# Attention loop of a graph kernel: folding one tile later and behind the projection, node statistics and masks regrouped

## The edit

On TensorE the folding `km` works on the tile of step `s - 8`, not `s - 7`, and stands behind the projection, not behind the attention sums. On VectorE a step now begins with the type masks `hm` (tile `s - 5`, not `s - 4`), the statistics of node pair `s - 1` (not `s`) and the residual sum of node pair `s - 6` (not `s - 5`); behind these come the wait for `cp` and `gb`, the relation masks `kvm`, the node passes, the statistics' combination, and `prod` as the last operation. ScalarE copies the message at the end of its step. The tile `hs` has three buffers, not two. GpSimd takes node pair `s - 7` in its addition, not `s - 6`.

```diff
@@ -792,10 +792,11 @@
             lp = lambda n, shape, dt: ctx.enter_context(nc.psum_tensor(f"att_{n}", shape, dt))
             ls, clear = phase_sems("att_")
             RX, RM, RN, RO, RB = 6, 4, 6, 5, 6
+            HS = 3
             xsd = lb("xsd", [P, RX, 2, RW], F32)
             hh = lb("hh", [P, 2, 2, D], F32)
             OTHERS = TYPES - 1
-            hs = lb("hs", [P, 2, 2, P], F32)
+            hs = lb("hs", [P, HS, 2, P], F32)
             hm = lb("hm", [P, 2, 2, OTHERS, P], F32)
             typeb = lb("typeb", [P, 2, P], BF16)
             typesT = lb("typesT", [P, 4, P], BF16)
@@ -896,7 +897,7 @@
                             v = k % RX
                             pool.wait_ge(got[v], k // RX * 32 + 32)
                             pool.tensor_copy(ats[:, place_of(k)], xsd[:, v, :, C_SO:C_IDX + 1]).then_inc(ats_ready, 1)
-                        u = s - 6
+                        u = s - 7
                         if on(u):
                             g, j0 = u // 2, u % 2 * 2
                             js = slice(j0, j0 + len(tiles_of(u)))
@@ -1019,12 +1020,6 @@
                             for e in range(2):
                                 nc.scalar.activation(hh[:, w, e], xsd[:, v, e, 0:D], ACT.Relu, bias=xsd[:, v, e, C_NMR:C_NMR + 1],
                                                      scale=xsd[:, v, e, C_RSTD:C_RSTD + 1]).then_inc(h_ready, 1)
-                        k = s - 8
-                        if on(k):
-                            n = place_of(k)
-                            act.wait_ge(km_ready, k + 1)
-                            act.wait_ge(prod_ready, k + 1)
-                            nc.scalar.activation(msg_all[:, n * P:(n + 1) * P], msgp, ACT.Copy).then_inc(msg_done, 1)
                         k = s - 6
                         if on(k):
                             act.wait_ge(proj_ready, k + 1)
@@ -1038,10 +1033,10 @@
                         if on(k):
                             act.wait_ge(h_seen, k + 1)
                             act.wait_ge(types_seen, min(s - 1, ET))
-                            if k >= 2:
-                                act.wait_ge(hm_ready, k - 1)
-                                act.wait_ge(proj_ready, k - 1)
-                            nc.scalar.activation(hs[:, k % 2], hT, ACT.Copy).then_inc(hs_ready, 1)
+                            if k >= HS:
+                                act.wait_ge(hm_ready, k - HS + 1)
+                                act.wait_ge(proj_ready, k - HS + 1)
+                            nc.scalar.activation(hs[:, k % HS], hT, ACT.Copy).then_inc(hs_ready, 1)
                         k = s - 2
                         if on(k):
                             act.wait_ge(types_seen, k + 1)
@@ -1058,6 +1053,12 @@
                                 m = nc.scalar.activation(nx1[g % RB][:, j], nx1[g % RB][:, j], ACT.Identity, bias=nnm[g % 2][:, j:j + 1],
                                                          scale=nrs[g % 2][:, j:j + 1])
                             m.then_inc(y_done, 1)
+                        k = s - 8
+                        if on(k):
+                            n = place_of(k)
+                            act.wait_ge(km_ready, k + 1)
+                            act.wait_ge(prod_ready, k + 1)
+                            nc.scalar.activation(msg_all[:, n * P:(n + 1) * P], msgp, ACT.Copy).then_inc(msg_done, 1)
 
                 @block.tensor
                 def _(pe):
@@ -1098,17 +1099,27 @@
                                 pe.wait_ge(q_ready, k)
                                 pe.wait_ge(kvs_ready, k)
                             pe.wait_ge(hs_ready, k + 1)
-                            nc.tensor.matmul(qp, w_q[:, 0], hs[:, w, 1], start=True, stop=False)
+                            nc.tensor.matmul(qp, w_q[:, 0], hs[:, k % HS, 1], start=True, stop=False)
                             for t in range(1, TYPES):
                                 nc.tensor.matmul(qp, w_q[:, t], hm[:, w, 1, t - 1], start=False, stop=False)
                             for e in range(2):
-                                nc.tensor.matmul(kvc[:, e], w_kv[:, 0, e], hs[:, w, 0], start=False, stop=False)
+                                nc.tensor.matmul(kvc[:, e], w_kv[:, 0, e], hs[:, k % HS, 0], start=False, stop=False)
                                 for t in range(1, TYPES):
                                     nc.tensor.matmul(kvc[:, e], w_kv[:, t, e], hm[:, w, 0, t - 1], start=False, stop=False)
                             nc.tensor.matmul(qp, bias9[:, 2], typesT[:, k % 4], start=False, stop=False)
                             for e in range(2):
                                 m = nc.tensor.matmul(kvc[:, e], bias9[:, e], typesT[:, k % 4], start=False, stop=e == 1)
                             m.then_inc(proj_ready, 1)
+                        k = s - 8
+                        if on(k):
+                            w = k % 2
+                            pe.wait_ge(kvm_ready, k + 1)
+                            if k >= 1:
+                                pe.wait_ge(prod_ready, k)
+                                pe.wait_ge(msg_done, k)
+                            for i in range(BANDS):
+                                m = nc.tensor.matmul(km[i * BAND:(i + 1) * BAND, 0:2], fold[:], kvm[:, w, i], start=True, stop=True)
+                            m.then_inc(km_ready, 1)
                         k = s - 4
                         if on(k):
                             pe.wait_ge(h_ready, k * 2 + 2)
@@ -1141,16 +1152,6 @@
                                                          prod[:, (c * NB + BLOCKS.index(b)) % RP],
                                                          start=j == 0, stop=b + 1 == own.stop // HEADS)
                                 m.then_inc(att_ready, 1)
-                        k = s - 7
-                        if on(k):
-                            w = k % 2
-                            pe.wait_ge(kvm_ready, k + 1)
-                            if k >= 1:
-                                pe.wait_ge(prod_ready, k)
-                                pe.wait_ge(msg_done, k)
-                            for i in range(BANDS):
-                                m = nc.tensor.matmul(km[i * BAND:(i + 1) * BAND, 0:2], fold[:], kvm[:, w, i], start=True, stop=True)
-                            m.then_inc(km_ready, 1)
                         k = s - 6
                         if on(k):
                             pe.wait_ge(kvs_ready, k + 1)
@@ -1203,6 +1204,27 @@
                     dve.memset(nmv[1][:], 1.0).then_inc(nst_done, 1)
                     sets[0] = 2
                     for s in range(STEPS):
+                        k = s - 5
+                        if on(k):
+                            w = k % 2
+                            dve.wait_ge(hs_ready, k + 1)
+                            dve.wait_ge(masks_in[k % RM], k // RM * 16 + 16)
+                            if k >= 2:
+                                dve.wait_ge(proj_ready, k - 1)
+                            dve.tensor_tensor(hm[:, w], hs[:, k % HS].rearrange("p e (o d) -> p e o d", o=1).to_broadcast([P, 2, OTHERS, P]),
+                                              mask_in_t[:, k % RM], ALU.mult).then_inc(hm_ready, 1)
+                        b = s - 1
+                        if on(b):
+                            dve.wait_ge(res_done, b + 1)
+                            if b >= 1:
+                                dve.wait_ge(mv1_done, b)
+                            at_b = moments(b, nx1[b // 2 % RB])
+                        u = s - 6
+                        if on(u):
+                            js = slice(u % 2 * 2, u % 2 * 2 + len(tiles_of(u)))
+                            x1 = nx1[u // 2 % RB][:, js]
+                            dve.wait_ge(x1_step, 2 * u + 2)
+                            dve.tensor_tensor(x1, x1, nxr[u // 2 % RN][:, js, 0:D], ALU.add).then_inc(x1_done, 1)
                         if on(s):
                             dve.wait_ge(c_ready, s + 1)
                         if on(s - 5):
@@ -1217,13 +1239,6 @@
                             dve.tensor_tensor(kvm[:, w], relp,
                                               rel_in[:, v, BLOCKS[k % RT]:BLOCKS[k % RT] + 1].rearrange("p (o q) e -> p o q e", o=1).to_broadcast([P, BANDS, 2, P]),
                                               ALU.mult).then_inc(kvm_ready, 1)
-                        k = s - 8
-                        if on(k):
-                            dve.wait_ge(km_ready, k + 1)
-                            dve.wait_ge(q_ready, k + 1)
-                            if k >= RP:
-                                dve.wait_ge(att_ready, sums_at(k - RP))
-                            dve.tensor_tensor(prod[:, k % RP], keyp, qT[:, k % 3], ALU.mult).then_inc(prod_ready, 1)
                         a = s
                         if on(a):
                             g, n = a // 2, len(tiles_of(a))
@@ -1235,34 +1250,26 @@
```

(34 more changed lines are left out.)

## The program it belongs to

```python
h = relu(layernorm(x))
k, q, v = type_proj(Wk, bk), type_proj(Wq, bq), type_proj(Wv, bv)   # by node type
for r in range(4):
    k_rot += where(edge_type == r, einsum('ehd,hdf->ehf', k[src], rel_att[r]), 0)
    msg   += where(edge_type == r, einsum('ehd,hdf->ehf', v[src], rel_msg[r]), 0)
att = (q[dst] * k_rot).sum(-1) * rel_pri[edge_type] / sqrt_dk
alpha = segment_softmax(att, dst)
aggr = segment_sum(msg * alpha, dst)                                # later stage
res = trans(gelu(aggr)) * a + h * (1 - a)
x = x + layernorm(res) * ln_g[node_type] + ln_b[node_type]
x = x + graphconv(graphconv(relu(layernorm(x))))
```

## The kernel as it stood

| | |
|---|---|
| time, median of 3 runs | 2280.26 us (2278.94 to 2280.28) |
| span of the profiled execution | 2490.6 us |
| busy over the whole span | PE 63%, PEld 47%, DVE 70%, ACT 47%, POOL 65% |
| 600 to 800 us: busy PE, PEld, DVE, ACT, POOL | 181.78, 148.32, 163.34, 150.61, 161.07 us of 200 |
| 600 to 800 us: granted TensorE clock | 1.00 |
| 600 to 800 us: DMA share, rate | 0.68, 164 GB/s |
| 600 to 1000 us: steps (count of `kvm`) | 84, so 4.76 us each |

### Its profile

The page is one execution under the profiler, slowest core; times in us unless marked ns, Lnnn a source line. Parts: engine busy times, 40 slices in busy tenths (PEclk is TensorE's granted clock), DMA queues, the critical chain, the costliest instruction groups (busy, mean ns, idle before and its releaser), DMA issues. The chain is left out here.

```text
span 2490.6 us, 51072 instructions
## 1 busy us (share of the span) xinstructions
PE 1575.9 (63%) x14080; PEld 1167.3 (47%) x14080; DVE 1737.1 (70%) x5827; ACT 1176.9 (47%) x3585; POOL 1623.9 (65%) x1813
## 2 busy tenths in 40 slices
PE   5810399889999999998719999524445276751100
PEld 1200277777777777777607777323434143430000
DVE  7999588888888888888688999646778266641110
ACT  6910377777777777777525666312333222210000
POOL 0058778878878877888406677566663666667774
PEclk9955699999999999999959999755555555555555
DMA  7469676666666666666414555333333344431110
GB/s 178 110 204 327 178 164 166 160 155 166 165 165 164 166 166 161 165 166 157 111 36 135 167 172 165 90 84 106 103 105 98 73 91 88 93 78 48 42 40 26
DMA packets 422980, 325.80 MB, mean 131 GB/s; under 512 B 70832, under 2 KB 377363, under 8 KB 419733
## 3 DMA queue, kind: packets, MB, share of 16 engines
q1 hardware_dynamic: 386480, 230.75, 34.0%
q0 software_dynamic: 31360, 63.55, 13.3%
q10 hardware_dynamic: 4882, 28.42, 2.9%
HBM read 193.31 MB, written 132.49 MB: 131 GB/s over the span
## 5 line engine op out<-in xcount | busy, mean ns | idle before, releaser
L891 POOL DMA_INDIRECT att_xsd<-xt,ends_i x392 | 421.8, 1076 | 95.5 <-issue 91.7
L1217 DVE TENSOR_TENSOR att_kvm<-att_rel,att_rel_in 128x1024 f32<-128x1024 f32 x196 | 239.9, 1224 | 166.5 <-PE att_rel L1091 142.5
L1891 PE MATMUL conv_pm<-w,conv_sT 128*128 128x128 f32 x392 | 154.7, 498 | 271.0 <-issue 244.7
L1905 DVE TENSOR_TENSOR_SCAN conv_sT<-keep,conv_sT,conv_pT 128x128 f32<-128x128 bf16 x195 | 92.7, 476 | 263.9 <-DMA t<-conv_res 167.8
L1854 POOL DMA_INDIRECT conv_row<-t,idx x196 | 185.8, 948 | 131.3 <-issue 51.1
L1725 POOL DMA_INDIRECT conv_row<-ta,idx x196 | 185.5, 947 | 124.2 <-PE conv_pT L1764 56.2
L1891 PEld LDWEIGHTS conv_pm<-w,conv_sT 128*128 128x128 f32 x392 | 98.6, 312 | 346.4 <-issue 303.3
L1107 PE MATMUL att_proj<-att_hm,w_kv 128*128 128x128 f32 x1568 | 240.4, 276 | 0.0
L1859 POOL DMA_INDIRECT out_dram<-conv_res,out_i x196 | 193.5, 987 | 59.7 <-issue 59.4
L906 POOL TENSOR_TENSOR att_not<-att_nx,rb_all 128x256 f32<-128x256 f32 x196 | 169.6, 865 | 87.9 <-DVE att_nx L1256 52.1
L1107 PEld LDWEIGHTS att_proj<-att_hm,w_kv 128*128 128x128 f32 x1568 | 208.1, 193 | 0.0
(11 more groups left out here) (273 smaller groups left out, 4905.9 us busy)
## 6 DMA issues: line engine op xcount, KB each, us to landing
xt<-xr ACTq DMA_DIRECT2D x23, 1173.0 KB
att_nxr<-xt SPq DMA_DIRECT2D x97, 262.0 KB
att_mask_in_t<-type_row SPq DMA_DIRECT2D x196, 128.0 KB
ta<-att_nx SPq DMA_DIRECT2D x97, 256.0 KB
out_dram<-att_not SPq DMA_DIRECT2D x97, 256.0 KB
xr<-in_x_dram SPq DMA_DIRECT2D x20, 1088.0 KB
xd_rows<-att_xsd SPq DMA_DIRECT2D x196, 65.5 KB
edge_xr<-xd_rows SPq DMA_DIRECT2D x28, 458.5 KB
```

The lines of the kernel that those rows point to most:

```text
L891: pool.indirect_dma_start(out=xsd[:, v, k, :], out_offset=None, in_=xt, in_offset=bass.IndirectOffsetOnAxis(ap=ends_i[:, n, k:k + 1], axis ...
L1217: dve.tensor_tensor(kvm[:, w], relp, rel_in[:, v, BLOCKS[k % RT]:BLOCKS[k % RT] + 1].rearrange("p (o q) e -> p o q e", o=1).to_broadcast([ ...
L1891: nc.tensor.matmul(pm[:, k % DEEP, 0:D], sT[:, k % R], w_2[:], start=True, stop=True).then_inc(m_ready, 1)
```

## Timing with the edit

Slower: a run takes 2.0% more time than it did.

The changed kernel takes 2325.99 us (2323.37 to 2327.02, 4 runs) against 2279.6 us of the kernel before beside it: the ratio is 1.0197, with a 95% interval of 1.0184 to 1.021. It is 46 us slower where 70 us less were forecast. Two slow executions, one of 6682.55 us of the kernel of the second experiment and one of 2315.69 us of the kernel before, say nothing of the kernels, and the ratios leave them out.

The account below looks back on a forecast made before the run. With VectorE's wait before kvm mostly gone, GpSimd was to bound the loop at 4.39 us a step: 0.37 x 196 = 73 us, less a little for waits of prod, gives 70 us gained. Predicted 2210 us, between 2168 and 2262.

Parts of the forecast that it names:

- The step length and the wait, from which the sum was built: Attention loop: a step takes 4.76 us, and VectorE idles 0.85 us a step before kvm, 71.4 us in 84 steps.
- The waits of over a microsecond beyond the end of the product they were put down to: VectorE before kvm: about 1.5 us every second step, reason unclear; if it stays, about 30 us are gained.
- TensorE and VectorE hand the tile `rel` to and fro, and an earlier release shortens the step: Attention loop: statistics and prod leave the stretch from kvm to the second node pass, so TensorE is released earlier.
- TensorE's floor: Attention loop: 4.21 us between relation products in short steps, nearly without idle; it would give 108 us.
- GpSimd's bound of 4.39 us a step: Attention loop: GpSimd has only 0.37 us of waits a step before its addition; without them 73 us are gained.
- The wait before the relation masks goes: VectorE before kvm: masks, statistics and residual sum fill the 0.85 us wait, which should mostly go.
- the folding no longer waits for `kvm`: TensorE's folding in the attention loop takes a tile masked a step earlier, so needs no kvm; no separate size given.
- "No work is removed", so the engines' floors stay: Attention loop: only which work fills the wait moves; floors taken were TensorE 4.21 us and GpSimd 4.39 us a step.
- A longer ring through the later statistics and `prod`: Attention loop: later statistics and prod waiting for folding behind projection add 0.1 us a step, 2300 us; slower 0.07.

Follow-up runs that it names:

- the second experiment: The changed kernel with TensorE's folding of tile s - 8 behind the transposes instead of behind the projection: 2299.2 us, ratio 1.0066.

## Looking back

### Why the prediction was wrong

The prediction said 2210 us and the kernel took 2326 us; the sign was wrong, not only the size. The main cause of the 46 us is TensorE's new order: with the folding between full-width products TensorE, which was already 98% busy in the attention loop, needs 81.4 ns of busy time per product instead of 78.8. The second cause is that VectorE's masks and residual sum now run beside GpSimd's addition and are slowed by it. The folding part of the change alone took the kernel from 2284.77 to 2316.36 us (+1.39%); the VectorE part alone took it from 2284.46 to 2296.93 us (+0.57%); both together +1.97%, which is their product.

- **The step length and the wait, from which the sum was built: the step that failed first.** The prediction took 4.76 us a step, and 0.85 us of VectorE's waiting before the relation masks, from a profile whose span was 210 us above the measured time. In an execution of 2278 us the same kernel has steps of 4.22 and 4.35 us, 4.31 us in the mean with the few long ones, and a wait of 0.31 us. The waits of over a microsecond beyond the end of the product they were put down to, which the prediction called unclear and nevertheless counted as gain in its sum, were not in the timed kernel.
- **TensorE and VectorE hand the tile `rel` to and fro, and an earlier release shortens the step: the mechanism was right, its worth was not.** In the undisturbed profile the relation product starts 0.15 us after VectorE's last read of the node operands in 134 of 138 steps without attention sums, so the hand-over did set these steps, at 4.22 us. The 4.21 us that the prediction took as TensorE's floor hold this wait. With the changed kernel's folding put next to the attention sums and GpSimd's addition cut to a quarter, such a step took 4.14 us, and one with attention sums 4.35 us as before. So this release could give about 0.08 us in 140 of the 195 steps, an estimate of 11 us, where 70 us were forecast.
- **GpSimd's bound of 4.39 us a step: wrong.** Undisturbed, the kernel before runs below it, at 4.31 us in the mean. Its addition took 729 ns there, not the 878 ns that the disturbed profile showed.
- **The wait before the relation masks goes: right, and worth nothing.** It fell from 29.2 us in 93 steps to 0.0. VectorE waited there for its turn in the hand-over, and time saved at that place was lost again in its longer masks and residual sum and in TensorE's longer list. That the folding no longer waits for `kvm` was right too, and small: these waits were 3.5 us in 400.
- **"No work is removed", so the engines' floors stay: wrong twice.** First, TensorE. Putting only the folding of the unchanged kernel between two transposes, with the same tile and all else alike, cost 0.61% (2284.46 to 2300.09 us). The weight tiles change shape from 128*128 to 128*32 and back once more a step, and the attention sums, also 128*32, lost the neighbour they shared a change with: a step with attention sums went from 4.35 to 4.59 us, one without from 4.22 to 4.25 us. These steps (0.24 x 55 + 0.03 x 140 us) make some 17 us, against 15.6 us measured. The Trainium skill states in "TensorEngine Tiling (Array Packing)", Key Properties, that a change of tiling mode drains TensorE; the trace agrees for these groups: in the changed kernel the full-width weight load behind the folding is 0.41 us late in every step (36.2 us in 88 steps), and the relation product's load behind the attention sums is late once more (0.20 us), where the kernel before has one such place in a step, ahead of the relation product. Second, VectorE. The masks and the residual sum have both inputs in SBUF, and in their new places they ran at the time of GpSimd's addition: 964 instead of 684 ns and 468 instead of 392 ns. With the addition cut to a quarter of its columns they took 710 and 409 ns. The Trainium skill states in "SBUF — State Buffer", SBUF: two separate sides, that such a VectorE operation and a GpSimd operation that reads SBUF exclude each other on a shared port; this too agrees, 0.69 us alone and 1.04 us with the addition beside it. In the changed kernel masks that started with 0.50 us of the addition left took 0.37 us longer, and additions that started with 0.65 us of the masks left took 1.24 us instead of 0.73: the later of the two waited for all but 0.10 to 0.14 us of the earlier.
- **A longer ring through the later statistics and `prod`, named as the way to a slower end, at 2300 us: there is a ring, but over another path, and it isn't the main cause.** `prod` didn't wait for the folding. With the folding ahead of the transposes, ScalarE's copy of them comes later, VectorE's masks wait for it (16.3 us in 87 steps) and TensorE's relation product in turn for VectorE (13.5 us). Breaking only this ring, by moving the masks behind the statistics, still left 2308.5 us, with TensorE 98% busy and 3% fewer products done than in the kernel before. What the ring costs by itself wasn't separated, since this move also shortened the masks, from 964 to 789 ns in the mean.
- **What accounts for the loss.** With the folding put behind the transposes and GpSimd's addition cut to a quarter, the changed kernel took 2279.69 us, 0.3% below the kernel before; the folding's new place also takes it out of the ring. Of the folding part's 31.6 us, 15.6 are shown for the break of the old neighbourhood alone. With the folding part alone, steps of 4.29 us, and 4.63 us with attention sums, instead of 4.22 and 4.35 us make some 25 us (0.07 x 140 + 0.28 x 55). The rest lies in single long steps (18 over 5 us instead of 8), and its cause was not isolated.

### What to carry to other kernels

Compare the span of a profile with the measured time before using any wait in it. A wait whose named releaser had ended a microsecond earlier, in an execution 9% too long, is no gain to be had. Where TensorE is 98% busy, a new order of its list has to be judged by what stands next to what: divide busy time by instructions before and after, since time lost between tile shapes is counted as busy here. Busy time can also hide a short wait: 0.08 us a step stood between folding and relation product without any idle shown ahead of the product. Look at how long after its last input an operation starts, step by step: always the same short time means that it waited for that input. Work moved into another engine's wait isn't free if it then runs beside an operation of GpSimd that reads the same memory path.

### What the runs showed of the hardware

- TensorE: a group of 128*32 products costs more by itself than next to another 128*32 group. Where TensorE set the step, the attention sums added 0.21 us to it next to the folding (4.14 to 4.35 us, both costs taken away), and 0.34 us alone (4.25 to 4.59 us, folding between the transposes). The 0.13 us between 4.22 and 4.35 us in the kernel before are less than their price, since the step without them waited for VectorE.
- VectorE and GpSimd: an addition of 0.72 us on GpSimd lengthened a two-input SBUF operation of VectorE by 0.31 us (0.41 to 0.72) or 0.35 us (0.69 to 1.04), when 0.43 or 0.48 us of it were left. The other way round, additions that started 0.65 us before the end of the masks took 1.24 us instead of 0.73. A GpSimd operation on only 128x4 elements went from 235 to 669 ns in the mean in the changed kernel.
- In one execution of an unchanged program 91 of 195 steps of the loop took over 5 us, most of them 1.0 to 1.2 us more than the 4.2 us of the others; in another execution of it 8 did. What made them was not tried.
